# An embedding tower on one core: pair dot products in four parts with table lookups in pieces between them, ids loaded one table at a time

## The diff under test

The dots of a tile come in four parts of 64 instead of two of 128, and behind each part stands one half (4 or 5 chunks) of a lookup, where before one whole lookup stood between the two halves and none behind the second. The lookups of the other steps are placed anew. A half of the dots is still one bank, and is reported done once. Spread ids come one table at a time into four buffers: SyncE loads the first four, and ScalarE issues the load for the lookup four further on each time it has copied out a lookup. The ring of one-hots has 13 places instead of 11. In the prologue ScalarE casts tables two ahead instead of one, and the first turn stands behind the second lookup. The split of W_top1 moves behind the second tile's dots. VectorE's split of the pairs stands before the second half of the dots. In the last unit the dots keep their order apart from a cut in four parts.

```diff
-ID_GROUPS = 3
-ID_BUFFERS = 2
-PER_ID_GROUP = -(-ONE_HOT_TABLES // ID_GROUPS)
+ID_BUFFERS = 4
...
+DOTS_PARTS = 2 * HALVES
+PART_GROUPS = GROUPS // DOTS_PARTS
+
+WHOLE, PIECES = (0, 2), ((0, 1), (1, 2))
...
-ONE_HOT_RING = 11
+ONE_HOT_RING = 13
...
+def whole(u, k):
+
+    yield "look up", u, k, WHOLE
+
+
+def dots_amid(u, j, lookups):
+
+
+    for part in range(DOTS_PARTS):
+        yield "dots", u, j, part
+        if lookups:
+            yield "look up", u + 1, lookups[part // 2], PIECES[part % 2]
+
+
 def prologue_steps():
 
 
-    turns = {0: (0, 0), 2: (0, 1), 3: (0, 2), 4: (0, 3), 5: (0, 4), 7: (1, 0)}
+    turns = {1: (0, 0), 3: (0, 1), 4: (0, 2), 6: (0, 3), 7: (0, 4), 8: (1, 0)}
     for k in range(ONE_HOT_TABLES):
-        yield "look up", 0, k
+        yield from whole(0, k)
         if k in turns:
             yield "turn", 0, *turns[k]
 
@@ -117,19 +133,15 @@
 def first_unit_steps(j):
 
     if j == 0:
-        yield "dots", 0, j, 0
-        yield "look up", 1, 0
-        yield "dots", 0, j, 1
+        yield from dots_amid(0, j, (0, 1))
     else:
-        for k, g in ((1, 1), (2, None), (3, 2), (4, None), (5, 3), (6, 4)):
-            if g is not None:
-                yield "turn", 0, j, g
-            yield "look up", 1, k
-        yield "dots", 0, j, 0
-        yield "look up", 1, 7
-        yield "dots", 0, j, 1
-        for k in range(8, ONE_HOT_TABLES):
-            yield "look up", 1, k
+        for g, k in ((1, 2), (2, 3), (3, None), (4, 4)):
+            yield "turn", 0, j, g
+            if k is not None:
+                yield from whole(1, k)
+        yield from dots_amid(0, j, (5, 6))
+        for k in range(7, ONE_HOT_TABLES):
+            yield from whole(1, k)
...
-        for g in range(BANKFULS - 1):
-            yield "look up", u + 1, g
-            yield "turn", u, j, g
-        yield "turn", u, j, BANKFULS - 1
-        yield "look up", u + 1, BANKFULS - 1
-        yield "dots", u, j, 0
-        yield "look up", u + 1, BANKFULS
-        yield "dots", u, j, 1
+        for k, turns in enumerate(((0,), (1, 2), (3, 4), ())):
+            yield from whole(u + 1, k)
+            for g in turns:
+                yield "turn", u, j, g
+        yield from dots_amid(u, j, (4, 5))
     else:
-        yield "look up", u + 1, BANKFULS + 1
         yield "turn", u, j, 0
         for g in range(1, 3):
             yield "hidden", u - 1, 2 * g - 2
             yield "hidden", u - 1, 2 * g - 1
             yield "turn", u, j, g
-        for k in range(BANKFULS + 2, ONE_HOT_TABLES - 1):
-            yield "look up", u + 1, k
+        for k in range(6, ONE_HOT_TABLES - 2):
+            yield from whole(u + 1, k)
         for g in range(3, BANKFULS):
             yield "turn", u, j, g
             yield "hidden", u - 1, H1_CHUNKS + g - 3
-        yield "dots", u, j, 0
-        yield "look up", u + 1, ONE_HOT_TABLES - 1
-        yield "dots", u, j, 1
+        yield from dots_amid(u, j, (ONE_HOT_TABLES - 2, ONE_HOT_TABLES - 1))
         yield "scores", u - 1
...
+        def chunks_in(k, piece):
+
+            return range(chunks_of[k] * piece[0] // 2, chunks_of[k] * piece[1] // 2)
+
+        def load_ids(engine, n):
+
+            u, k = LOOKUPS[n]
+            engine.dma_start(
+                ids_spread[:, n % ID_BUFFERS, :],
+                one_hot_ids[u : u + 1, k * UNIT : (k + 1) * UNIT].partition_broadcast(P),
+            ).then_inc(spread_landed[n % ID_BUFFERS], 16)
...
-            def load_ids(n):
-
-                if n >= ID_BUFFERS:
-                    sp.wait_ge(one_hot_ready, made_for[n - ID_BUFFERS])
-                u, first = n // ID_GROUPS, n % ID_GROUPS * PER_ID_GROUP
-                here = min(PER_ID_GROUP, ONE_HOT_TABLES - first)
-                sp.dma_start(
-                    ids_spread[:, n % ID_BUFFERS, :here, :].rearrange("p k x -> p (k x)"),
-                    one_hot_ids[u : u + 1, first * UNIT : (first + here) * UNIT].partition_broadcast(P),
-                ).then_inc(spread_landed[n % ID_BUFFERS], 16)
...
+            load_ids(sp, 0)
             load_table(0)
-            load_ids(0)
+            load_ids(sp, 1)
             load_table(1)
             load_dense(0)
-            load_ids(1)
+            for n in range(2, ID_BUFFERS):
+                load_ids(sp, n)
             load_table(2)
             sp.dma_start(ids_all[:, first_ids:], ids_v[:, first_ids:]).then_inc(ids_landed, 16)
             for k in range(3, ONE_HOT_TABLES):
                 load_table(k)
-                if k == ONE_HOT_TABLES - 3:
-                    load_ids(2)
-            load_ids(3)
...
+                if turn_of[u, k] + ID_BUFFERS < len(LOOKUPS):
+                    load_ids(act, turn_of[u, k] + ID_BUFFERS)
...
             split_table(0)
+            split_table(1)
             for kind, *x in prologue_steps():
                 if kind == "look up":
-                    u, k = x
-                    if k + 1 < ONE_HOT_TABLES:
-                        split_table(k + 1)
+                    u, k, _ = x
+                    if k + 2 < ONE_HOT_TABLES:
+                        split_table(k + 2)
                     lookup_out(u, k)
...
-                            if x[2] == 0:
-                                if 1 <= u < LAST and j == 0:
-                                    split_pairs(u - 1)
+                            if x[2] == 0 and 1 <= u < LAST and j == 0:
+                                split_pairs(u - 1)
+                            elif x[2] == DOTS_PARTS // 2 - 1:
                                 dots_out(u, j)
-                                if u == 0 and j == 0:
+                                if (u, j) == (0, 1):
...
-            def one_hots(u, k):
+            def one_hots(u, k, piece):
 
                 r, kind = rows_of[k], chunk_kinds.index(chunks_of[k])
-                n = u * ID_GROUPS + k // PER_ID_GROUP
+                n = turn_of[u, k]
                 dve.wait_ge(spread_landed[n % ID_BUFFERS], (n // ID_BUFFERS + 1) * 16)
-                for c in range(chunks_of[k]):
+                for c in chunks_in(k, piece):
                     i = first_hot[u, k] + c
                     if i >= ONE_HOT_RING:
                         dve.wait_ge(one_hot_used, i - ONE_HOT_RING + 1)
                     nc.vector.tensor_scalar(
-                        one_hot[:r, i % ONE_HOT_RING, :], ids_spread[:r, n % ID_BUFFERS, k % PER_ID_GROUP, :],
+                        one_hot[:r, i % ONE_HOT_RING, :], ids_spread[:r, n % ID_BUFFERS, :],
                         row_number[:r, kind, c : c + 1], None, ALU.is_equal,
...
-                        elif kind == "dots" and x[2] == 1:
-                            if u == 0 and j == 0:
-                                split_w1()
+                        elif kind == "dots" and x[2] == DOTS_PARTS // 2 and u >= 1 and j == 0:
+                            split_pairs(u - 1)
+                        elif kind == "dots" and x[2] == DOTS_PARTS - 1:
 
                             if (u, j) in AFTER_DOTS:
                                 one_hots(*AFTER_DOTS[u, j])
-                            if u >= 1 and j == 0:
-                                split_pairs(u - 1)
                             dots_out(u, j)
+                            if (u, j) == (0, 1):
+                                split_w1()
...
-            def lookup(u, k):
+            def lookup(u, k, piece):
 
                 use = ACC_USE["look up", u, k]
                 bank = acc_bank(("look up", u, k))
-                if use >= ACC_BANKS:
+                if use >= ACC_BANKS and piece != PIECES[1]:
                     pe.wait_ge(acc_read, use - ACC_BANKS + 1)
                 r, c0 = rows_of[k], first_chunk[k]
-                for c in range(chunks_of[k]):
+                for c in chunks_in(k, piece):
...
-            def dot_products(u, j, half):
-
-                q, t = u % 2, u * TILES_PER_UNIT + j
-                if half == 0:
+            def dot_products(u, j, part):
+
+                q, t, half = u % 2, u * TILES_PER_UNIT + j, part * HALVES // DOTS_PARTS
+                if part == 0:
                     turns = (t + 1) * BANKFULS
                     for b in range(2):
                         pe.wait_ge(turned_read[b], (turns + 1 - b) // 2)
@@ -820,15 +822,16 @@
                             pe.wait_ge(dots_blank, HALVES)
                 if t >= 1:
                     pe.wait_ge(dots_read[half], t)
-                for x in range(HALF_GROUPS):
+                for g in range(part * PART_GROUPS, (part + 1) * PART_GROUPS):
                     for s in range(SAMPLES_PER_GROUP):
-                        at = ((half * HALF_GROUPS + x) * SAMPLES_PER_GROUP + s) * VECTORS
+                        at = (g * SAMPLES_PER_GROUP + s) * VECTORS
                         vectors = E[:, q, j, at : at + VECTORS]
                         last = nc.tensor.matmul(
-                            dots[half][s * QUADRANT : s * QUADRANT + VECTORS, x, :VECTORS], vectors, vectors,
```

(45 more changed lines are left out.)

## What the kernel has to compute

```python
e = jnp.stack([tbl_f[ids[:, f]] for f in range(26)], axis=1)      # 2048 x 26 x 128
combined = jnp.concatenate([dense[:, None, :], e], axis=1)         # 27 vectors a sample
inter = jnp.einsum("bnd,bmd->bnm", combined, combined)[:, TRIU_I, TRIU_J]   # 351 pairs
h = jnp.concatenate([dense, inter, dense], axis=1)                 # 607
h = jnp.maximum(h @ W_top1 + b_top1, 0.0)                          # 512
h = jnp.maximum(h @ W_top2 + b_top2, 0.0)                          # 256
y = h @ W_top3                                                     # 1
```

## The kernel as it stood

| | |
|---|---|
| median of 3 | 393.88 us (389.45 to 395.0) |
| profiled execution, its own time | 395.26 us |
| its span | 393.5 us |
| PE busy | 339.9 us, 86% |
| DVE busy | 223.4 us, 57% |
| ACT busy | 171.7 us, 44% |
| POOL busy | 265.7 us, 68% |
| mean granted TensorE clock | 0.965 of full speed |

### One profiled run, no edit

The page is one execution under the profiler, slowest core; times in us unless marked ns, Lnnn a source line. Parts: engine busy times, 40 slices in busy tenths (PEclk is TensorE's granted clock), DMA queues, the critical chain, the costliest instruction groups (busy, mean ns, idle before and its releaser), DMA issues.

```text
span 393.5 us, 14380 instructions
## 1 busy us (share of the span) xinstructions
PE 339.9 (86%) x6232; PEld 316.2 (80%) x6232; DVE 223.4 (57%) x664; ACT 171.7 (44%) x339; POOL 265.7 (68%) x282
## 2 busy tenths in 40 slices
PE   0686899998899989897999989998999999239597
PEld 0675679897889889796989989998989898238596
DVE  3798979998437864293738783596439560000000
ACT  2554444254442645263443545263527353323522
POOL 6777777777777777777777777777777777730010
PEclk9988999999999999999899999999999999859989
DMA  7998533364324533264324642363326422541230
GB/s 203 258 242 239 166 89 112 94 171 131 104 55 117 146 108 97 53 170 134 108 51 128 174 104 63 100 157 109 97 59 172 132 64 54 131 143 19 42 53 7
DMA packets 47324, 45.80 MB, mean 116 GB/s; under 512 B 31881, under 2 KB 37728, under 8 KB 47262
## 3 DMA queue, kind: packets, MB, share of 16 engines
q1 hardware_dynamic: 37612, 26.80, 25.3%
q0 software_dynamic: 8800, 17.95, 17.6%
q10 hardware_dynamic: 850, 0.15, 0.2%
HBM read 38.88 MB, written 5.98 MB: 114 GB/s over the span
## 4 chain that ended last, share of the span: by engine, by line
PE 70%; DMA 9%; issue 6%; DVE 5%; POOL 4%; SPq 3%; ACT 2%; DVEq 0%; ACTq 0%
PE acc L793 16%; PE acc L794 14%; PE dots L827 12%; PE acc L853 8%; PE acc L869 7%; PE turned L807 6%; POOL rows L454 4%; DVE one_hot L718 4%; PE acc L845 3%; DMA ids_spread<-one_hot_ids_in 3%; DMA products_scratch<-prods 3%; DMA rows<-table_in,ids_all 2%; SPq L513 2%; PE acc L903 2%; PE acc L881 2%
## 5 line engine op out<-in xcount | busy, mean ns | idle before, releaser
L454 POOL DMA_INDIRECT rows<-table_in,ids_all x272 | 263.2, 968 | 84.1 <-issue 77.4
L718 DVE TENSOR_SCALAR one_hot<-ids_spread,row_number 125x256 fp32r<-125x256 int32 x624 | 194.4, 386 | 80.2 <-PE acc L794 55.9
L793 PE MATMUL acc<-one_hot,table_hi 125*128 125x256 f32 x624 | 163.3, 300 | 17.6 <-DVE one_hot L718 16.6
L794 PE MATMUL acc<-one_hot,table_lo 125*128 125x256 f32 x624 | 154.9, 285 | 0.0
L793 PEld LDWEIGHTS acc<-one_hot,table_hi 125*128 125x128 f32 x624 | 121.2, 194 | 22.4 <-issue 11.4
L794 PEld LDWEIGHTS acc<-one_hot,table_lo 125*128 125x128 f32 x624 | 121.8, 195 | 0.3 <-issue 0.3
L607 ACT COPY E<-acc 128x128 f32<-128x128 f32 x144 | 46.3, 433 | 99.5 <-PE acc L794 99.5
L621 ACT COPY E<-turned 128x512 f32<-128x512 f32 (+1 forms) x80 | 82.7, 1058 | 4.2 <-PE turned L807 4.2
L827 PE MATMUL dots<-E 128*27 128x27 f32 x4096 | 55.0, 193 | 16.1 <-issue 10.5
L827 PEld LDWEIGHTS dots<-E 128*27 128x27 f32 x4096 | 45.1, 104 | 28.0 <-issue 21.0
L807 PE MATMUL turned<-identity,rows 128*128 128x128 f32 x288 | 44.4, 276 | 4.7 <-DMA rows<-table_in,ids_all 3.3
(11 more groups left out here) (40 smaller groups left out, 152.2 us busy)
## 6 DMA issues: line engine op xcount, KB each, us to landing
ids_spread<-one_hot_ids_in SPq DMA_DIRECT2D x24, 384.0 KB, 4.0
products_scratch<-prods SPq DMA_DIRECT2D x28, 182.2 KB
rows<-table_in,ids_all POOLq DMA_INDIRECT x272
E<-table_in SPq DMA_DIRECT2D x5, 448.0 KB
pairs_t<-products_scratch SPq DMA_DIRECT2D x14, 117.0 KB
late_stages<-table_in SPq DMA_DIRECT2D x2, 560.0 KB
rows<-dense_in SPq DMA_DIRECT2D x8, 128.0 KB, 2.4
pairs_t<-products_scratch SPq DMA_DIRECT2D x7, 104.0 KB
```

The source lines that it names most:

```text
L454: pool.indirect_dma_start(out=rows[:, j, n, :], out_offset=None, in_=tables[f], in_offset=bass.IndirectOffsetOnAxis(ap=ids_all[:, col : co ...
L718: nc.vector.tensor_scalar(one_hot[:r, i % ONE_HOT_RING, :], ids_spread[:r, n % ID_BUFFERS, k % PER_ID_GROUP, :], row_number[:r, kind, c : ...
L793: nc.tensor.matmul(bank[:, :UNIT], table_hi[:r, c0 + c, :], hot, start=(c == 0), stop=False)
L794: nc.tensor.matmul(bank[:, :UNIT], table_lo[:r, c0 + c, :], hot, start=False, stop=(c == chunks_of[k] - 1)).then_inc(one_hot_used, 1)
```

## A guess before measuring

TensorE was taken to bound the kernel between the prologue and the last unit. From 393.9 us, 6 for pauses in the dots and 2.5 for the start came off and 1 for ids was added: about 386 us, range 379 to 394.

## On the chip

New time over old: 1.0246, so slower.

The changed kernel takes 403.57 us (median of 4, 400.44 to 404.8) beside 393.7 us for the kernel before: ratio 1.0246, 95% interval 1.0195 to 1.0297. It is slower by about 10 us; whether by over 2% the interval leaves open. The profiled execution has a span of 400.5 us and a time of 402.35 us, against 393.5 and 395.26.

A forecast was written before the change was run, and what follows sets the result against it.

The forecast's parts named there:

- the sum: Whole kernel: 393.9 - 6 - 2.5 + 1, about 386 us, from pauses in the dots, the start and the ids.
- so only TensorE's idle time can be won there, since the change leaves its matmuls as they are: Between prologue and last unit: TensorE is busy 44.4 of 46 us, VectorE 30.7, so gains come only from TensorE's idle time.
- the removal of VectorE's waits for ids: After the prologue: worth almost nothing, as TensorE hardly waits for VectorE there.
- The pauses in the dots: Inside the dots: TensorE waits 10.5 us in 10 pauses put down to issue; 6 us of it won.
- the instruction stream falls behind in a burst of short matmuls: In the dots: explains the pauses; bursts of 64 with lookup chunks behind each let it catch up, except in the last unit.
- The start: Prologue: casting two tables ahead and a ring of 13 close a few of VectorE's gaps, winning 2 to 3 us.
- The charge of 1 us for the ids: ScalarE's 68 id loads between its copies, each with about two and a half lookups to land: 1 us lost.
- The way to the other side: Each of 14 tiles' last dots: late ids and fewer one-hots ahead starve TensorE about 1 us, pauses kept: about 403 us.
- A 7% chance of slower by over 2%: Whole kernel: chance 0.07 of slower by over 2%, beside 0.47 faster by over 2% and 0.46 within 2%.

## Review

### Why the prediction was wrong

**The main cause.** The forecast was 386 us, and 403.6 us were measured. The cause is one line of the change that the sum left out altogether: VectorE's subtraction for the pairs was moved from behind the one-hots that follow a tile's dots to the middle of those dots. There it has to wait for products that are still on their way through DRAM, while one-hots that TensorE needs next stand behind it in VectorE's stream. With that subtraction alone put back, the changed kernel took 387.8 us instead of 403.6 (about 14 us less by the ratios to the old kernel), and five units of the middle took 205.6 us instead of 222.5. With that subtraction alone moved early in the old kernel, where one lookup's one-hots were still owed, it took 413.3 us instead of 392.1. It costs in both kernels and either way round, so it is the place of the wait and not the new order of lookups or dots.

The Trainium skill, "PSUM — Partial Sum Buffer", Engine vs sequencer instructions, says that the queues of ScalarE and VectorE are strictly first in, first out. This case's trace agrees: VectorE stood for 4.00 us before the subtraction and made the next one-hot right behind it.

**The step that failed: "so only TensorE's idle time can be won there, since the change leaves its matmuls as they are".** The step went from TensorE being busy 44.4 of 46 us to looking for gains and losses in its idle time as it was, and it put the moved subtraction at nothing, without a reason. VectorE was busy only 30.7 of these 46 us, but busy time doesn't tell when a result is due. The runs showed that one wait of VectorE, put ahead of one-hots that were owed, gave TensorE 12.5 us of new waits in five units, and with the subtraction put back alone it had none there. VectorE's idle time was no reserve, because its subtraction had to follow a trip of 15 us and more through DRAM. I called the removal of VectorE's waits for ids "worth almost nothing". That removal wasn't the cause either: with it kept and the subtraction put back, the subtraction waited 10.5 us in five units, and TensorE for no one-hot.

**The lost time is not only the waiting.** In the five units TensorE waited 12.5 us for one-hots, in five waits. In or after four of them its granted clock also fell, from 2.4 to 1.2 GHz. Of the 16.9 us by which these units are longer than with the subtraction put back, 11.3 are more idle time of TensorE (13.9 against 2.6 us) and 5.6 more busy time (208.6 against 203.0) for the same matmuls. These rows of the changed kernel are cut into 2 us around the longest wait, 4.3 us; behind the length stand the busy times, then the granted clock, the DMA share and GB/s:

```profile
178.00:180.00 2.00, 0.18 (x21) 0.07 (x8) 0.00 (x0) 0.00 (x0) 1.56 (x2) 1.00 0.29 68
180.00:182.00 2.00, 0.00 (x0) 0.00 (x0) 0.91 (x2) 1.78 (x4) 1.53 (x2) 0.58 0.32 72
182.00:184.00 2.00, 1.54 (x7) 1.57 (x8) 2.00 (x8) 0.00 (x0) 1.70 (x2) 0.50 0.37 96
184.00:186.00 2.00, 2.00 (x70) 1.72 (x69) 0.92 (x3) 0.00 (x0) 1.39 (x3) 0.50 0.16 41
```

The mean clock of the five units was 1.00, 0.93, 0.96, 0.96 and 0.96, and it was 1.00 in all five with the subtraction put back. As an estimate from these, (1 - clock) times length gives 3.3 + 1.8 + 1.7 + 1.8 = 8.6 us as the most that the half clock cost; part of it fell on time in which TensorE idled anyway, and 5.6 us is what the busy times show. The unit with the longest wait was also the longest, 47.3 us, where it took 41.7 us with the subtraction put back. The Trainium skill, "TensorE: Matmul & The Clock Gate", HAM oscillation — how this bites in real kernels, describes the same pattern: a wait for a DMA in every turn of a loop, after which each turn starts at the lower clock. By that section a wait costs more than its length, and the trace agrees, with 5.6 us of longer busy time beside 12.5 us of waits.

**The pauses in the dots: about right in size.** I counted 6 of 10.5 us as won. They fell to 4.4 us, so 6.1 us were. With the subtraction put back they were 5.4 us, and 8.1 us when the lookups between the dots were whole again. That the instruction stream falls behind in a burst of short matmuls was argued only: no run touched it. The times of those last two kernels, 387.8 and 389.2 us, don't tell them apart, so that the pauses give back their full length in time isn't shown.

**The start: right in the trace, not in the time.** I counted 2 to 3 us. The first dots began at 45.3 us instead of 48.7. That difference isn't steady: with the subtraction put back they began at 48.2 us, since the first matmul could start only at 11.2 us. From the first matmul to the first dots the new prologue took 35.4 to 36.9 us in four kernels, the old one 39.6 and 40.9 in two. But the new prologue alone in the old kernel gave a ratio of 1.0008 (0.9962 to 1.0054), so at most 1.5 us of the lead was kept to the end.

**The charge of 1 us for the ids: no wait shows it.** ScalarE issued 68 loads at 0.335 us each, and VectorE never waited for one in the changed kernel, and 1.2 us in all with the subtraction put back. ScalarE also waits for the pairs in each unit, 23.2 us over five units in the changed kernel, and 23.0 us with the subtraction put back, where TensorE had no waits for one-hots: that wait was harmless there.

**The way to the other side had the right time and the wrong reason.** I named 403 us, by late ids, too few one-hots made ahead of a tile's last dots, and the pauses kept. Its own terms don't give that sum: 14 waits of 1 us come to 408 us, or to 405 with 2.5 us won at the start. That the measured time was close to it is luck. TensorE was starved of one-hots indeed, but the ids were on time and more than half of the pauses were gone. With the subtraction put back, the one-hots made ahead of the last part sufficed: TensorE had no such wait in the five units. A 7% chance of slower by over 2% was too little for a change that reorders the stream of an engine that feeds TensorE.

**What the rest of the change is worth.** With the subtraction in its old place all other parts together take 387.8 us, ratio 0.9884 (0.9781 to 0.9986) to the kernel before. The forecast of 386 us was near what the change does without that line, in part by luck: the sum had 7.5 us won, and 4.3 us were (387.8 beside 392.1 us). In the five units, 205.6 us against 211.0, the pauses in the dots fell from 6.6 to 2.2 us. What the ring of 13 places and the loads of ids by table are worth was not measured apart.

### What to carry to other kernels

When a diff reorders an engine's stream, list each wait that it moves, what it waits for and how long that takes, and what stands behind it that another engine will ask for meanwhile; a wait for a trip through DRAM (15 us and more here) belongs behind all the work that is due before the trip can end. A low busy share is no licence to skip this: it doesn't say when the results are due. And where TensorE is the engine that waits, expect more than the wait itself, since its clock may fall after it.

### What the hardware showed that I had not expected

The granted clock fell after short waits. TensorE was at full speed until the wait of 4.3 us (178.2 to 182.5 us) had begun, and at half from within it until at least 186 us, as shown above. Another wait, of 2.4 us, had the clock at 0.53 in the 2 us that followed it, in these rows of the changed kernel:

```profile
226.00:228.00 2.00, 0.55 (x4) 0.54 (x4) 1.92 (x5) 0.93 (x3) 1.60 (x2) 1.00 0.62 114
228.00:230.00 2.00, 2.00 (x69) 1.70 (x68) 1.53 (x6) 0.00 (x0) 1.49 (x2) 0.53 0.29 81
230.00:232.00 2.00, 2.00 (x28) 1.88 (x19) 1.60 (x6) 0.00 (x0) 1.39 (x3) 0.62 0.17 43
```

After the wait of 1.75 us that ended at 137.00 us it stayed at 1.00 all through that unit. Four such drops came in these five units, and none with the subtraction put back.

The length of a wait alone doesn't decide it. With the subtraction put back, TensorE waited 2.40 us for a one-hot at 75.35 us, and the clock was 1.00 all through that unit. In the old kernel it fell after a pause of 1.30 us inside the dots, which ended at 185.19 us. These are the rows of the two units:

```profile
72.54:122.28 49.74, 46.78 (x809) 42.86 (x808) 35.16 (x106) 20.93 (x43) 37.56 (x40) 1.00 0.46 109
```

```profile
167.03:211.26 44.23, 42.04 (x776) 39.48 (x777) 26.18 (x82) 19.76 (x40) 33.56 (x36) 0.96 0.41 110
```

What sets off the fall stays open.
